# Corner matmuls for half of the blur, and batch-norm moments aggregated per tile, in a four-layer convolution kernel

## What was changed

In the first channel group of both iterations `blur_pair` takes the place of two units: the block between different halves becomes a 64x64 corner at its own position in the array, and both halves' banks are filled before the first is handed on. Two helpers of the other engines move to follow that order. Each tile's batch-norm statistics are aggregated to mean and variance per image and channel in the tile, stored as two numbers instead of six, in an order that makes the load between the passes contiguous per partition; `batch_norm_factors` then works on these. The f16 split of the blur matrix, which nothing reads, is dropped.

```diff
+
+
+def moments_of(stats):
+
+    tiles, rows, _ = stats.shape
+    return stats.rearrange("t p s -> (t p s)")[0:tiles * rows * C * 2].rearrange("(p t s) -> t p s", p=rows, t=tiles)
...
     HANDED["blur"] = blur
-    with (
-        nc.sbuf_tensor("bl_f", [P, 2 * HW], F32) as f,
-        nc.semaphore("bl_in") as bl_in,
-        nc.semaphore("bl_hi") as bl_hi,
-        nc.semaphore("bl_lo") as bl_lo,
-        nc.Block() as block,
-    ):
-        @block.sync
-        def _(sp):
-            sp.dma_start(f[:], blur).then_inc(bl_in, 16)
-
+    with nc.semaphore("bl_copied") as bl_copied, nc.Block() as block:
         @block.vector
         def _(dve):
-            dve.wait_ge(bl_in, 16)
-            dve.tensor_scalar(b_hi, f[:], BLUR_SCALE, None, ALU.mult).then_inc(bl_hi, 1)
-            dve.wait_ge(bl_hi, 1)
-            dve.scalar_tensor_tensor(b_lo, f[:], BLUR_SCALE, b_hi, ALU.mult, ALU.subtract).then_inc(bl_lo, 1)
-            dve.tensor_copy(ident16, ident).then_inc(bl_lo, 1)
+            dve.tensor_copy(ident16, ident).then_inc(bl_copied, 1)
 
 
 def batch_norm_factors(nc, layer, tiles, stats, lin_b, gamma, beta, factor, offset):
...
-        all_stats = ctx.enter_context(nc.sbuf_tensor(f"{layer}_bn_all", [P, tiles, C, STAT], F32))
-        mv = ctx.enter_context(nc.sbuf_tensor(f"{layer}_bn_mv", [P, C, 2], F32))
+        all_stats = ctx.enter_context(nc.sbuf_tensor(f"{layer}_bn_all", [P, tiles, C, 2], F32))
+        apart = ctx.enter_context(nc.sbuf_tensor(f"{layer}_bn_apart", [P, tiles, C], F32))
...
-            sp.dma_start(all_stats[:].rearrange("p t c s -> p t (c s)"), stats.rearrange("t p s -> p t s")).then_inc(bn_in, 16)
+            sp.dma_start(all_stats[:].rearrange("p t c s -> p t (c s)"), moments_of(stats).rearrange("t p s -> p t s")).then_inc(bn_in, 16)
-            pool.memset(ones[:], 1.0 / P).then_inc(ones_done, 1)
+            pool.memset(ones[:], 1.0 / (P * tiles)).then_inc(ones_done, 1)
...
 
             dve.wait_ge(bn_in, 64)
-            for c in range(C):
-                last = dve.bn_aggr(mv[:, c, :], all_stats[:, :, c, :])
-            then_wait(last)
-            dve.tensor_copy(mean[:], mv[:, :, 0]).then_inc(means, 1)
+            dve.tensor_reduce(mean[:], all_stats[:, :, :, 0].rearrange("p t c -> p c t"), mybir.AxisListType.X, ALU.add).then_inc(means, 1)
 
             then_wait(dve.tensor_reduce(bias[:], lb[:].rearrange("p i o -> p o i"), mybir.AxisListType.X, ALU.add))
             dve.wait_ge(mean_sum, 1)
             then_wait(dve.tensor_copy(mean[:], ps[:, 0, 0:C]))
 
-            then_wait(dve.tensor_tensor(dev[:], mv[:, :, 0], mean[:], ALU.subtract))
-            then_wait(dve.tensor_tensor(dev[:], dev[:], dev[:], ALU.mult))
-            dve.tensor_tensor(dev[:], dev[:], mv[:, :, 1], ALU.add).then_inc(spread, 1)
+            then_wait(dve.tensor_tensor(apart[:], all_stats[:, :, :, 0], mean[:].unsqueeze(1).broadcast_to([P, tiles, C]), ALU.subtract))
+            then_wait(dve.tensor_tensor(apart[:], apart[:], apart[:], ALU.mult))
+            then_wait(dve.tensor_tensor(apart[:], apart[:], all_stats[:, :, :, 1], ALU.add))
+            dve.tensor_reduce(dev[:], apart[:].rearrange("p t c -> p c t"), mybir.AxisListType.X, ALU.add).then_inc(spread, 1)
             dve.wait_ge(var_sum, 1)
             dve.tensor_scalar(dev[:], ps[:, 1, 0:C], BN_EPS, None, ALU.add).then_inc(var_ready, 1)
             dve.wait_ge(root_done, 2)
...
-                    sp.dma_start(stats_d[t.times(1, -1)], y_st[:].rearrange("p c s -> p (c s)")).then_inc(st_stored, 16)
+                    sp.dma_start(moments_of(stats_d)[t.times(1, -1)], y_mv[:].rearrange("p c s -> p (c s)")).then_inc(st_stored, 16)
...
                     dve.wait_ge(y1_done, t.times(4))
                     need(dve, st_stored, t.times(16, -16))
                     for c in range(C):
-                        last = dve.bn_stats(y_st[:, c, :], y1[:, :, H * c:H * c + H])
+                        dve.bn_stats(y_st[:, c, :], y1[:, :, H * c:H * c + H])
+                    dve.drain()
+                    for c in range(C):
+                        last = dve.bn_aggr(y_mv[:, c, :], y_st[:, c, :])
                     last.then_inc(y1_stats, 1)
...
-                    sp.dma_start(stats_d[t.times(1, -2)], y_st[:].rearrange("p c s -> p (c s)")).then_inc(st_stored, 16)
+                    sp.dma_start(moments_of(stats_d)[t.times(1, -2)], y_mv[:].rearrange("p c s -> p (c s)")).then_inc(st_stored, 16)
...
+            def blur_pair(t, it, cg):
+
+                u = 4 * it + 2 * cg
+                top, low = slice(0, P // 2), slice(P // 2, P)
+                m = [flat(part(mask, t.place(2), cg, h)) for h in range(2)]
+                s = [flat(part(sq, it, cg, h)) for h in range(2)]
+                pe.wait_ge(mask_done if it else mask_in, t.times(4, 2 * cg + 2))
+                for o in range(2):
+                    need(pe, fsq_done, t.times(8, u + o - 1))
+                    need(pe, diff_done, t.times(8, u + o - 1))
+                    nc.tensor.matmul(f_ps[o][:], blur[:, o, P * o:P * o + P], m[o], start=True, stop=False, skip_group_check=True)
+                nc.tensor.matmul(f_ps[0][low], blur[top, 1, P // 2:P], m[1][top], start=False, stop=True,
+                                 tile_position=(0, P // 2), skip_group_check=True).then_inc(f_done, 1)
+                nc.tensor.matmul(f_ps[1][top], blur[low, 0, P:P + P // 2], m[0][low], start=False, stop=True,
+                                 tile_position=(P // 2, 0), skip_group_check=True).then_inc(f_done, 1)
+                pe.wait_ge(sq_done[it], t.times(2, cg + 1))
+                for o in range(2):
+                    need(pe, var_done, t.times(8, u + o - 1))
+                    nc.tensor.matmul(q_ps[o][:], blur[:, o, P * o:P * o + P], s[o], start=True, stop=False, skip_group_check=True)
+                nc.tensor.matmul(q_ps[0][low], blur[top, 1, P // 2:P], s[1][top], start=False, stop=True,
+                                 tile_position=(0, P // 2), skip_group_check=True).then_inc(q_done, 1)
+                nc.tensor.matmul(q_ps[1][top], blur[low, 0, P:P + P // 2], s[0][low], start=False, stop=True,
+                                 tile_position=(P // 2, 0), skip_group_check=True).then_inc(q_done, 1)
+
...
                 if cur:
-                    unit(t, 0, 0, 0)
-                    unit(t, 0, 0, 1)
+                    blur_pair(t, 0, 0)
...
                 if cur:
-                    unit(t, 1, 0, 0)
-                    unit(t, 1, 0, 1)
+                    blur_pair(t, 1, 0)
...
                     normalise(t - 1, 1, x3hat[:], x3[:], x3hat_done)
                 if cur:
                     fsquare(t, 1, 0, 0)
+                    fsquare(t, 1, 0, 1)
                 if old:
                     copy_y3(t - 2, 2)
                     copy_y3(t - 2, 3)
                 if cur:
                     square(t, 1, 1)
-                    fsquare(t, 1, 0, 1)
                 if nxt:
                     square(t + 1, 0, 0)
                 if cur:
...
                     differences(t, 1, 0, 0)
+                    differences(t, 1, 0, 1)
                 if old:
                     dve.wait_ge(y3_done, t.times(4, -4))
                     need(dve, st_stored, t.times(16, -32))
                     for c in range(C):
-                        last = dve.bn_stats(y_st[:, c, :], y3[:, :, H * c:H * c + H])
+                        dve.bn_stats(y_st[:, c, :], y3[:, :, H * c:H * c + H])
+                    dve.drain()
+                    for c in range(C):
+                        last = dve.bn_aggr(y_mv[:, c, :], y_st[:, c, :])
                     last.then_inc(y3_stats, 1)
-                if cur:
-                    differences(t, 1, 0, 1)
                 if cur:
                     differences(t, 1, 1, 0)
                     weighted(t, 1, 0, 0)
```

More of the change, by code:

```diff
@@ L413, in pass_1 @@
         y_st = sb("p1_y_st", [P, C, STAT])
+        y_mv = sb("p1_y_mv", [P, C, 2])
         tt_ps = [ctx.enter_context(nc.psum_tensor(f"p1_tt{i}", [P, BANK], F32)) for i in range(2)]
@@ L706, in pass_2 @@
         y_st = sb("p2_y_st", [P, C, STAT])
+        y_mv = sb("p2_y_mv", [P, C, 2])
         st = [sb(f"p2_st{i}", [P, GROUPS, STAT]) for i in range(2)]
```

## The computation

```python
# x: (8192, 8, 16, 16) f32
x = x + tt_matvec(cores, gn(x)) + bias            # layer 0: 2048 x 2048 linear map
x = x + relu(batch_norm(conv3x3(gn(x)) + b))      # layer 1: statistics over batch, h, w
x = x + (smooth(gn(x)) > 0.5)                     # layer 2
x = x + relu(batch_norm(conv3x3(gn(x)) + b))      # layer 3

def smooth(x):
    mask = clip(x, 0, 1)
    for _ in range(2):
        f = blur7x7(mask)                         # Gaussian, per channel, zero padded
        var = max(blur7x7(mask * mask) - f * f, 0)
        w = exp(-10 * var)
        mask = w * f + (1 - w) * mask
    return mask
```

## Where the time went without the edit

| | |
|---|---|
| time, median of three runs | 6626.39 us |
| the profiled execution: time, span | 6626.84 us, 6625.1 us |
| TensorE busy | 5951.9 us (90%) |
| VectorE, ScalarE, GpSimd busy | 3602.7 (54%), 2630.3 (40%), 1417.0 us (21%) |
| blur matmuls, `p_f` and `p_q` | 966.3 and 962.4 us, 2048 records each |
| one weight load of a blur record | 190 ns |

### Its profile

How to read it: one execution, slowest core, us unless ns; L and a number is a source line. 1 busy time by engine, 2 the same in 40 slices (tenths; PEclk the granted TensorE clock), 3 DMA queues, 4 the chain that set the end, 5 groups by cost and what they waited for, 6 DMA issues and landing times. The chain is left out here.

```text
span 6625.1 us, 86912 instructions
## 1 busy us (share of the span) xinstructions
PE 5951.9 (90%) x30376; PEld 3270.2 (49%) x30376; DVE 3602.7 (54%) x6989; ACT 2630.3 (40%) x4163; POOL 1417.0 (21%) x1615
## 2 busy tenths in 40 slices
PE   7999999999999999999995999999999999997000
PEld 5555555555555555555552555555555555554000
DVE  5333333333333333333335888888888888886333
ACT  2111111111111111111114777777777777774777
POOL 1111111111111111121112333333333333331000
PEclk9999999999999999999997999999999999999555
DMA  0111111111111111111113333333233332321999
GB/s 34 58 58 58 66 69 58 58 58 58 58 58 69 67 58 58 58 58 58 62 61 106 112 106 111 103 103 114 103 115 102 103 115 102 115 90 68 388 425 403
DMA packets 117744, 683.95 MB, mean 103 GB/s; under 512 B 30728, under 2 KB 35080, under 8 KB 35336
## 3 DMA queue, kind: packets, MB, share of 16 engines
q1 hardware_dynamic: 117392, 679.48, 27.6%
HBM read 340.74 MB, written 338.69 MB: 103 GB/s over the span
## 5 line engine op out<-in xcount | busy, mean ns | idle before, releaser
L526 PE MATMUL p_tt<-tt_hi,p_xT_hi 128*128 128x512 f16 x4096 | 1553.0, 379 | 21.1 <-issue 19.9
L526 PE MATMUL p_tt<-tt_lo,p_xT_hi 128*128 128x512 f16 x4096 | 1552.8, 379 | 0.0
L526 PE MATMUL p_tt<-tt_hi,p_xT_lo 128*128 128x512 f16 x4096 | 1552.6, 379 | 0.0
L609 DVE SCALAR_TENSOR_TENSOR p_x<-p_tt,p_x 128x512 f32<-128x512 f32 x256 | 177.1, 692 | 1747.2 <-PE p_tt L526 1747.2
L855 PE MATMUL p_f<-p_mask,p_blur 128*128 128x512 f32 x2048 | 966.3, 594 | 1.0 <-ACT p_fsq L949 1.0
L861 PE MATMUL p_q<-p_sq,p_blur 128*128 128x512 f32 x2048 | 962.4, 592 | 1.4 <-ACT p_sq L965 1.4
L567 ACT ACTIVATE p_xT_hi<-p_tr 128x512 f16<-128x512 f32 x256 | 132.6, 602 | 1991.1 <-PE p_tr L516 1991.1
L526 PEld LDWEIGHTS p_tt<-tt_hi,p_xT_hi 128*128 128x128 f16 x4096 | 400.9, 98 | 493.1 <-issue 24.3
L526 PEld LDWEIGHTS p_tt<-tt_hi,p_xT_lo 128*128 128x128 f16 x4096 | 400.8, 98 | 483.6 <-issue 0.6
L526 PEld LDWEIGHTS p_tt<-tt_lo,p_xT_hi 128*128 128x128 f16 x4096 | 400.9, 98 | 469.9 <-issue 0.3
L861 PEld LDWEIGHTS p_q<-p_sq,p_blur 128*128 128x128 f32 x2048 | 389.0, 190 | 491.6 <-issue 472.6
(11 more groups left out here) (123 smaller groups left out, 9010.4 us busy)
## 6 DMA issues: line engine op xcount, KB each, us to landing
x_rows<-p_x SPq DMA_DIRECT2D x128, 1024.0 KB, 4.8
y_rows<-p_y SPq DMA_DIRECT2D x128, 1024.0 KB, 3.9
p_y<-y_rows SPq DMA_DIRECT2D x128, 1024.0 KB, 7.8
p_x<-x_rows SPq DMA_DIRECT2D x128, 1024.0 KB, 7.1
p_x<-in_x_dram SPq DMA_DIRECT2D x64, 1024.0 KB, 6.8
out_dram<-p_relu SPq DMA_DIRECT2D x64, 1024.0 KB, 9.1
y_stats<-p_y_st SPq DMA_DIRECT2D x128, 24.0 KB, 1.5
p_bias<-in_L_conv_bias_dram SPq DMA_DIRECT2D x1, 1024.0 KB, 4.8
```

What stands on the lines that cost most here:

```text
L526: last = nc.tensor.matmul(tt_ps[n % 2][:], a[:, k, :], group(b[:, k, :], n), start=(k == 0 and i == 0), stop=(k == BLOCKS - 1 and i == 2))
L609: dve.scalar_tensor_tensor(group(x1[:], g).rearrange("p (n k) -> p n k", k=W), tt_ps[g % 2][:].rearrange("p (k n) -> p n k", k=W), 1.0 / T ...
```

## Measured

New time over old: 0.9763, so faster.

The changed kernel takes 6468.45 us (median of four runs, 6465.35 to 6469.37) against 6625.36 us before (four runs): ratio 0.9763, 95% interval 0.9746 to 0.978, 156.9 us less. The profiled execution spans 6463.6 us, 161.5 us less than before.

What follows compares the result with a forecast made beforehand. TensorE was taken as the bound where the blur acts, busy 1000.00 of 1000.00 us. From 6626 us, 110 came off for the blur and 40 for serial work, and 15 was added for stalls: 6490 us, range 6370 to 6595.

Steps and rivals of the forecast that it cites:

- The way to slower that the prediction named: Blur on TensorE: corners do not overlap, each corner's first weight load exposed, 97 us; about 6700 us, chance of slower 0.08.
- The size of the overlap: Corner pairs on TensorE: only first corner's second record and second corner's first run together, 0.43 us four times per tile.
- complete overlap: Corner pairs on TensorE: a pair costs 0.86 instead of 1.72 us, saving 3.43 us per tile, 220 us over 64 tiles.
- the two bounds: Blur on TensorE: nothing gained without overlap of the corners, 220 us gained with complete overlap.
- the middle, 110 us: Blur on TensorE: records start in order, so corners overlap in part, saving 110 us in all.
- The serial work between the passes: Between the passes: shorter aggregation and load save some 18 us, twice; dropping the blur split about 4; together 40 us.
- Stalls of the pairs: Blur pairs: both banks needed free sooner and first q given later, charged as 15 us of new stalls.
- This hides: VectorE, per tile: eight more aggregates, about 0.8 us, fit into 7 us free per tile and so cost nothing.

## Looking back

### Why the prediction was right

It forecast 6490 us, in a range of 6370 to 6595; 6468.45 us was measured, against 6625.36 us before. The mechanism was right; that the sum came this close is in part luck, as its terms show. The main cause is the one that it named: pairs of 64x64 corner matmuls run side by side on TensorE, the bound of pass 2, where it was busy 1000 of 1000 us both before and after. With the blur pairs alone the kernel took 6487.11 us instead of 6624.98, 137.9 of the 156.9 us. With each corner moved behind its own bank's full matmul, so that no two stand together, it took 6763.44 us, slower than before: one corner alone lasts 1.0 us, as long as two side by side. The way to slower that the prediction named, corners that do not overlap and weight loads that stand exposed, is what that order gives; it had put it at about 6700 us.

- **The size of the overlap was the term that was off.** The prediction took 110 us for the blur, on the step that the two records of which each f32 matmul consists start in order, so that only the first corner's second record meets the second corner's first: 0.43 us saved per bank pair (two corners, which complete the banks of both halves). The trace of the changed kernel shows the records alternating: both corners' first records at 4812.08 and 4812.09 us, both second ones at 4812.56 and 4812.57. The overlap is complete. But it does not save the 0.86 us per bank pair, 220 us in all, that the prediction gave complete overlap: with their two full matmuls they cost 2.82 us for `f` and 2.92 for `q` instead of 3.43, so 0.61 and 0.51 us are saved.
- **The cost of changing between full and corner matmuls**, which the prediction's sum put at nothing, takes the remainder: the corners start 0.09 us late, at 4812.08 instead of 4811.99, their second records follow at 0.48 instead of 0.43 us, and the next full matmul starts 0.53 instead of 0.43 us behind those; `q`'s full matmuls, which follow corners, take 0.10 us more in addition. So 2.26 us per tile are saved where complete overlap would have saved 3.43: some 75 us less over 64 tiles. With the blur pairs alone 137.9 us were gained, between the two bounds. That the middle, 110 us, came near is luck: too little overlap and no cost of the changes are errors of opposite sign. At the changes the weight load begins together with its matmul and not a record ahead; whether the load or the change of position itself costs the time, no run separates.
- The Trainium skill ("TensorE: Matmul & The Clock Gate", Part 3) states that matmuls at separate tile positions run at the same time; the trace agrees, with starts 0.01 us apart. It also states that matmuls start and end in strict order. Between the two corners as whole matmuls the trace agrees, as both records of the first start 0.01 us ahead of those of the second. What failed is carrying this over to single records, as the prediction did: the first corner's second record starts 0.47 us after the second corner's first.
- **The serial work between the passes** was put at 40 us. From the last statistics of pass 1 to VectorE's first step for the next convolution's weights it fell from 46.7 us (3477.89 to 3524.61) to 26.4 (3491.00 to 3517.35), and behind pass 2, up to the batch norm's offsets, from 35.9 us (6101.43 to 6137.36) to 19.1 (5958.99 to 5978.06): 37 us. That was right.
- **Stalls of the pairs**, 15 us because a pair needs both banks free sooner and gives its first `q` later, did not come: TensorE has no idle time between 3700 and 5900 us of the changed kernel.
- **"This hides", said of the eight aggregates per tile** on VectorE, held in pass 2 and failed in pass 1. With the statistics alone a tile of pass 2 lasts 39.47 us in the mean, as before. But pass 1 ended 13.1 us later, 12.2 us of it at the 14 turns of its loop: TensorE stood 27.1 us there instead of 19.9, and three turns were followed by 3.4 us at 1.2 GHz. No matmul waits for the aggregates, but the statistics' store does, and with it the 1 MB load that SyncE issues behind it (0.7 us later than before); by the traces the transfer of instructions that ends a turn began 1.70 us behind the start of TensorE's branch instead of 1.14, about when that load ended. No run tested this path by itself. With only the drain and the aggregates of pass 1 added to the kernel before, the same turns were long (26.9 us), and the kernel took 6638.28 us beside 6625.52. So the statistics part alone gains 21.7 us (6603.32 us), not 37. This loss and the stalls that did not come nearly cancel, which is luck too; the 22 us by which the sum missed are in the main what the blur gained beyond 110 us.

### What to carry to other kernels

Where TensorE bounds a stage and a weight block has only a corner that is not zero, find a second such corner on other rows and columns of the array and issue the two next to each other: here that pair took 1.01 us, a corner alone 0.99 to 1.00 us, and a full matmul 0.86 us. Change between full and corner matmuls seldom, since each change cost 0.1 to 0.2 us; groups of more than two corners were not tried. Time added on an engine with slack can still lengthen the turn of a loop on the bounding engine, as the aggregates did here by 12 us in 14 turns: compare the turns, not only the tiles between them, and look at which transfers are issued behind the added work. Whether issuing the load ahead of the statistics' store would win the 12 us back was not tried.

### What the runs showed of the hardware

- Two f32 matmuls of 512 columns on disjoint 64x64 corners of the array run their two records each in alternation: first records 0.01 us apart, second records 0.48 us later, 1.01 us from the first start to the next full matmul; one corner alone takes 0.99 to 1.00 us.
- A full f32 matmul of 512 columns takes 0.86 us between full ones and 1.06 us between two corners.
- At each of the 14 turns of the loop of pass 1 one 16 KB transfer of instructions begins during TensorE's branch, and the first matmul follows 2.5 to 2.6 us behind its start in the mean. Where the tile's data transfers ended 1.82 instead of 1.18 us behind the branch's start, it began at 1.70 instead of 1.14 us, and TensorE's idle time rose from 1.2 to 1.7 us per turn to 1.8 to 2.1 us. Some of the longer turns, none of the shorter, were followed by 3.4 us at 1.2 GHz, in which records start 0.43 instead of 0.22 us apart. The length alone does not sort them: in the changed kernel this followed idle times of 2.00 and 2.01 us, but not those of 2.04 and 2.08 us.
